# Linear attention in a conv and mixer kernel: keys left unnormalised, K and V per image, jobs of four token tiles

**Trace summary.** How to read it: one execution, slowest core, us unless ns; L and a number is a source line. 1 busy time by engine, 2 the same in 40 slices (tenths; PEclk the granted TensorE clock), 3 DMA queues, 4 the chain that set the end, 5 groups by cost and what they waited for, 6 DMA issues and landing times. The chain is left out here.

```text
span 397.7 us, 6529 instructions; the slowest of 8 cores (389.6 to 397.7 us)
## 1 busy us (share of the span) xinstructions
PE 359.4 (90%) x2458; PEld 232.2 (58%) x2458; DVE 246.8 (62%) x402; ACT 229.1 (58%) x480; POOL 116.4 (29%) x119
## 2 busy tenths in 40 slices
PE   0977899999998968999999989999999879899996
PEld 0666794337996847433454785226997759333332
DVE  0999436886587956689744735886687964511111
ACT  3825745772359906756546534774248935665662
POOL 2799100000001899799900000000000740001000
PEclk9995989999999988699999989999999977699999
DMA  7400056000000000000101106100000000000111
GB/s 191 173 2 0 1 189 145 0 2 2 2 2 1 1 2 0 0 2 1 71 0 46 48 2 144 25 0 2 2 2 0 2 0 2 1 0 2 69 46 48
DMA packets 4606, 12.17 MB, mean 31 GB/s; under 512 B 736, under 2 KB 3424, under 8 KB 4320
## 3 DMA queue, kind: packets, MB, share of 16 engines
q1 hardware_dynamic: 4576, 11.76, 10.0%
HBM read 5.22 MB, written 3.21 MB: 21 GB/s over the span
## 5 line engine op out<-in xcount | busy, mean ns | idle before, releaser
L1286 ACT ACTIVATE big<-ps,up_b 128x448 f32<-128x448 f32 x112 | 62.8, 634 | 42.0 <-PE ps L1103 41.8
L1103 PE MATMUL ps<-u_sb,up_w 64*128 64x448 f32 x224 | 59.7, 611 | 2.6 <-DVE tk L1453 2.6
L1515 POOL MEMSET tk<- 112x8 f32 x14 | 1.6, 112 | 169.3 <-PE ps L1036 169.3
L1118 PE MATMUL ps<-big,kept_w 128*64 128x448 f32 x224 | 47.4, 550 | 0.0
L1330 DVE TENSOR_SCALAR big<-ps,kept_w 128x392 f32<-128x392 f32 (+1 forms) x64 | 37.9, 636 | 11.2 <-PE ps L935 10.4
L1173 ACT ACTIVATE big<-ps,kept_w 128x392 f32<-128x392 f32 (+1 forms) x64 | 34.8, 595 | 15.8 <-PE ps L935 14.2
L1103 PEld LDWEIGHTS ps<-u_sb,up_w 64*128 64x128 f32 x224 | 23.0, 201 | 35.5 <-ACT big L1286 15.0
L474 DVE SCALAR_TENSOR_TENSOR x<-xin,first_w,x 128x880 f32<-128x880 f32 (+6 forms) x21 | 43.1, 2053 | 0.5
L478 DVE TENSOR_REDUCE ln_sum<-sq 112x8 f32<-112x512 f32 x42 | 28.6, 681 | 16.3 <-ACT sq L1261 10.4
L1535 POOL TENSOR_SCALAR ostage<-u_sb,first_w,y_b 128x448 f32<-128x448 f32 x14 | 17.8, 1271 | 55.9 <-DVE u_sb L1463 32.8
L935 PE MATMUL ps<-parts,l_w 32*128 32x392 f32 (+1 forms) x256 | 33.1, 550 | 0.6 <-DMA parts<-parts 0.6
(11 more groups left out here) (147 smaller groups left out, 673.7 us busy)
## 6 DMA issues: line engine op xcount, KB each, us to landing
parts<-parts SPq DMA_DIRECT2D x24, 98.0 KB, 2.2
xin<-in_x_dram SPq DMA_DIRECT2D x1, 1568.0 KB, 9.0
out_dram<-ostage SPq DMA_DIRECT2D x2, 672.0 KB, 3.0
big<-in_prep_dram SPq DMA_DIRECT2D x1, 1089.0 KB, 12.8
xin<-in_x_dram SPq DMA_DIRECT2D x1, 896.0 KB, 7.7
parts<-parts SPq DMA_DIRECT2D x8, 112.0 KB, 2.3
out_dram<-ostage SPq DMA_DIRECT2D x2, 448.0 KB, 2.5
out_dram<-ostage SPq DMA_DIRECT2D x4, 224.0 KB, 1.9
```

The lines of the kernel that those rows point to most:

```text
L1103: pe.matmul(bank(UP_BANKS[job], CH), up_w[rows, u * P:(u + 1) * P], u_sb[rows, c % U_SLOTS, :], start=True, stop=True).then_inc(up_mm, 1)
L1118: mm = pe.matmul(ps[b * C:(b + 1) * C, DOWN_BANKS[c], 0:CH], wt["w_down"][:, u * C:(u + 1) * C], m_hid[:, c % 2, 2 * u + b, :], start=(u = ...
L1286: act.activation(m_hid[:, c % 2, j, :], bank(UP_BANKS[job], CH), ACT.Gelu, bias=up_b[:, j // 2:j // 2 + 1]).then_inc(gelu_out, 1)
```

**Starting point.**

- time, median of 3 runs: 399.63 us (398.93 to 400.7)
- profiled execution: 399.89 us
- its span, slowest core: 397.7 us (cores 389.6 to 397.7)
- PE busy: 359.4 us, 90%
- DVE busy: 246.8 us, 62%
- ACT busy: 229.1 us, 58%
- POOL busy: 116.4 us, 29%

**Reference program.**

```python
def _ln(x, g, b):
    mu = jnp.mean(x, axis=-1, keepdims=True)
    var = jnp.mean((x - mu) ** 2, axis=-1, keepdims=True)
    return (x - mu) * jax.lax.rsqrt(var + EPS) * g + b

x = conv3x3_depthwise(x) + x
x = x + _afno(_ln(x, n1_g, n1_b), ...)      # FFT, block MLP, shrink, inverse FFT
x = _ln(x, n2_g, n2_b)
h = x.reshape(Bx, Hx * Wx, C)               # tokens of an image, C = 64
q, k, v = split(h, wq, bq), split(h, wk, bk), split(h, wv, bv)
k = _ln(k, lnk_g, lnk_b)                    # over the 8 channels of a head
v = _ln(v, lnv_g, lnv_b)
kv = jnp.einsum('bhnd,bhne->bhde', k, v) / N
x = x + (jnp.einsum('bhnd,bhde->bhne', q, kv) merged) @ wo.T + bo
x = _ln(x, n3_g, n3_b)
x = x + gelu(x @ w_up.T + b_up) @ w_down.T + b_down
```

**Change tried.** Keys are no longer scaled. The two deviations of a head are multiplied, and the reciprocal of that product scales V; the bias column of V holds that reciprocal times V's deviation, and the deviations of K ride along as 16 extra columns of the keys. A job is four tiles in two banks, and each image's K and V come from a matmul of 64 rows. The lag between projection and products is three jobs, of four tiles each. GpSimd scales the values of all jobs but the last; the first three projections are issued at every second step of the loop before.

```diff
-KV_JOBS = NT // 2
-KV_AHEAD, KV_LAG = 6, 6
+KV_JOBS = NT // 4
+KV_TILES = 4
+KV_LAG = 3
+KV_X3 = (1, 3, 5)
-VALUES_DVE = tuple(range(0, KV_JOBS, 3)) + (KV_JOBS - 1,)
+VALUES_DVE = (KV_JOBS - 1,)
...
+        def weights(t):
+            return kv_rstd[0:T2, t % 4, :].rearrange("p (s h) -> p s h", h=KH)
+        def stds(t, which):
+            return kk[0:T2, t % 4, 0::2, P + which * KH:P + (which + 1) * KH]
+        def kv_banks(t):
+            return ps[0:T2, 2 * (t % 3):2 * (t % 3) + 2, :]
...
 def kv(t):                                   # TensorE
+    if t < len(KV_X3):
+        pe.wait_ge(x3_out, KV_X3[t])
+    else:
+        pe.wait_ge(x3_out, t + 1)
+        pe.wait_ge(kc_out, t - 2)
+    for s in range(KV_TILES):
+        at = (KV_TILES * t + s) * T2
+        for b in range(2):
+            lanes = slice(b * C, (b + 1) * C)
+            mm = pe.matmul(kv_banks(t)[:, b, s * P:(s + 1) * P], x3[lanes, at:at + T2],
+                           kv_w[lanes, :], start=True, stop=True)
 def kv_products(t):
-    pe.wait_ge(k_hat, t + 1)
+    pe.wait_ge(k_first, t + 1)
     wait_values(pe, t)
+    for s in range(KV_TILES):
+        mm = pe.matmul(bank(6, P + KH), vhat[0:T2, t % 3, s, :], kk[0:T2, t % 4, 2 * s, 0:P + KH], ...)
...
-for t in range(KV_AHEAD, KV_JOBS + KV_LAG):
+for t in range(KV_LAG, KV_JOBS + KV_LAG):
     if t < KV_JOBS:
         kv(t)
     if t >= KV_LAG:
         kv_products(t - KV_LAG)
...
 def kv_copy(t):                              # ScalarE
+    if t >= 4:
+        act.wait_ge(kv_acc, t - 3)
+    act.activation(kk[0:T2, t % 4, :, 0:P]..., kv_banks(t)..., ACT.Copy).then_inc(kc_out, 1)
-for t in range(2, KV_JOBS):
-    if t + 2 < KV_JOBS:
-        kv_square(t + 2)
+for t in range(KV_JOBS):
     kv_deviation(t)
-    if t + 2 < KV_JOBS:
-        kv_copy(t + 2)
+    if t + KV_LAG < KV_JOBS:
+        kv_square(t + KV_LAG)
+        kv_copy(t + KV_LAG)
...
+def kv_product(t):                           # VectorE
+    dve.wait_ge(kv_stdd, t + 1)
+    dve.tensor_tensor(kv_prod[...], stds(t, 0), stds(t, 1), ALU.mult).then_inc(kv_prodd, 1)
+kv_squares_sum(0)
+for t in range(KV_JOBS):
+    if t + 1 < KV_JOBS:
+        kv_squares_sum(t + 1)
+    kv_product(t)
+    kv_inverse(t)
+    if t in VALUES_DVE:
+        values(t)
...
 for t in range(KV_JOBS):                     # GpSimd
     pool.wait_ge(kv_rstdd, t + 1)
     pool.wait_ge(kc_out, t + 1)
     if t >= 3:
         pool.wait_ge(kv_acc, t - 2)
-    pool.tensor_tensor(khat[...], src, by.broadcast_to([T2, 2, P // DH, DH]), ALU.mult).then_inc(k_hat, 1)
+    pool.tensor_tensor(vhat[0:T2, t % 3, :, :]...[:, :, :, 0], weights(t), stds(t, 1), ALU.mult).then_inc(k_first, 1)
     if t not in VALUES_DVE:
         norm_values(pool, t, v_pool)
```

More of the change, by code:

```diff
@@ L83 @@
 HS = 64
+KH = P // DH
+KK = P + 2 * KH
 TAPS = [(dy, dx) for dy in range(3) for dx in range(3) if (dy, dx) != (1, 1)]
@@ L255, in build @@
             ["n1_g", "n1_b", "n2_g", "n2_b", "n3_g", "n3_b", "bq", "bk", "bv", "bo", "lnv_g", "lnv_b", "b_down"])}
-        kv_w = sb("kv_w", [P, 2 * P])
+        kv_w = sb("kv_w", [P, P])
         wo_v, wq_g, gc = sb("wo_v", [P, P]), sb("wq_g", [P, P]), sb("gc", [P, P])
@@ L282, in build @@
         m_hid = big
[L284 to L290, removed]
+        free = big.rearrange("p n u t -> p (n u t)")
+        kk = free[:, 0:4 * 2 * KV_TILES * KK].rearrange("p (j n c) -> p j n c", n=2 * KV_TILES, c=KK)
+        kv_sq = free[:, 4 * 2 * KV_TILES * KK:4 * 2 * KV_TILES * KK + 4 * BANK].rearrange("p (j c) -> p j c", j=2)
+        vhat = sb("vhat", [P, 3, KV_TILES, P])
         sx = sb("sx", [P, 2 * KW * HS])
@@ L296, in build @@
         ln_sum, ln_std, ln_rstd = (sb("ln_" + n, [P, NT * 2]) for n in ("sum", "std", "rstd"))
-        kv_sum, kv_std = (sb("kv_" + n, [P, 2, BANK // DH]) for n in ("sum", "std"))
+        kv_sum = sb("kv_sum", [P, 2, KV_TILES * 2 * KH])
+        kv_prod, kv_rstd = sb("kv_prod", [P, 2, KV_TILES * KH]), sb("kv_rstd", [P, 4, KV_TILES * KH])
         tap_p = sb("tap_p", [P, (NCH - NEXT_DVE) * CH])
-        kv_rstd = sb("kv_rstd", [P, 4, BANK // DH])
         eps = sb("eps", [P, 1])
-        kv_masked, kvt = sb("kv_masked", [P, P]), sb("kvt", [P, P])
+        kv_masked, kv_offset, kvt = sb("kv_masked", [P, P]), sb("kv_offset", [P, P]), sb("kvt", [P, P])
         t1 = sb("t1", [P, P])
@@ L333, in build @@
             sem(n) for n in ("ln2_mm", "ln2_sq", "ln2_sum", "ln2_std", "ln2_rstd", "ln2_out", "x3_mm", "x3_out"))
-        kv_mm, kc_out, kv_sqd, kv_summed, kv_stdd, kv_rstdd, k_hat, kv_acc = (
-            sem(n) for n in ("kv_mm", "kc_out", "kv_sqd", "kv_summed", "kv_stdd", "kv_rstdd", "k_hat", "kv_acc"))
+        kv_mm, kc_out, kv_sqd, kv_summed, kv_stdd, kv_prodd, kv_rstdd, k_first, kv_acc = (
+            sem(n) for n in ("kv_mm", "kc_out", "kv_sqd", "kv_summed", "kv_stdd", "kv_prodd", "kv_rstdd", "k_first", "kv_acc"))
         kvt_ready, kv_chain, t1_mm, t1_out, mix_mm, mix_ready = (
@@ L377, in norm_values @@
         def norm_values(eng, t, done):
-            src, by = head_tiles(t, 1)
+            values = kk[0:T2, t % 4, 1::2, 0:P].rearrange("p s (h d) -> p s h d", d=DH)
             eng.tensor_tensor(vhat[0:T2, t % 3, :, :].rearrange("p s (h d) -> p s h d", d=DH)[:, :, :, 1:],
-                              src[:, :, :, 1:], by.broadcast_to([T2, 2, P // DH, DH - 1]), ALU.mult)\
+                              values[:, :, :, 1:], weights(t).unsqueeze(3).broadcast_to([T2, KV_TILES, KH, DH - 1]), ALU.mult)\
                .then_inc(done, 1)
[L384 to L388, removed]
+        def weights(t):
[4 more added lines that the diff above has]
+            return ps[0:T2, 2 * (t % 3):2 * (t % 3) + 2, :]
         def pair_rows(k):
@@ L585, in _ @@
                 pool.memset(eps[:, :], EPS).then_inc(eps_set, 1)
-                pool.memset(vhat[:, :, :, :], 1.0)
-                pool.memset(khat[:, :, :, :], 1.0)
                 pool.memset(spec[:, :, :, H:HS], 0.0)
@@ L788, in folded_copies @@
                     act.wait_ge(w_fold_mm, 1)
-                    act.activation(kv_w[:, :], ps[:, 3, 0:2 * P], ACT.Copy)
+                    for b in range(2):
+                        lanes = slice(b * C, (b + 1) * C)
+                        act.activation(kv_w[lanes, :].rearrange("p (v c) -> p v c", c=C),
+                                       ps[lanes, 3, 0:2 * P].rearrange("p (v i c) -> p v i c", i=2, c=C)[:, :, b], ACT.Copy)
                     act.activation(gc[:, :], ps[:, 3, 2 * P:3 * P], ACT.Copy)
@@ L1007, in _ @@
                             t = 4 * g + s
-                            mm = pe.transpose(ps[0:DW, g, s * P:(s + 1) * P], sx[:, t * DW:(t + 1) * DW], eye[:, :])
+                            mm = pe.transpose(ps[0:DW, g + 1, s * P:(s + 1) * P], sx[:, t * DW:(t + 1) * DW], eye[:, :])
                         mm.then_inc(vt_mm, 1)
                     def kv(t):
[L1013 to L1019, removed]
+                        if t < len(KV_X3):
[5 more added lines that the diff above has]
+                            at = (KV_TILES * t + s) * T2
+                            for b in range(2):
+                                lanes = slice(b * C, (b + 1) * C)
+                                mm = pe.matmul(kv_banks(t)[:, b, s * P:(s + 1) * P], x3[lanes, at:at + T2],
+                                               kv_w[lanes, :], start=True, stop=True)
                         mm.then_inc(kv_mm, 1)
                     def kv_products(t):
-                        pe.wait_ge(k_hat, t + 1)
+                        pe.wait_ge(k_first, t + 1)
                         wait_values(pe, t)
-                        for s in range(2):
-                            mm = pe.matmul(bank(6, P + 2), vhat[0:T2, t % 3, s, :], khat[0:T2, t % 3, s, :],
-                                           start=(t == 0 and s == 0), stop=(t == KV_JOBS - 1 and s == 1))
+                        for s in range(KV_TILES):
+                            mm = pe.matmul(bank(6, P + KH), vhat[0:T2, t % 3, s, :], kk[0:T2, t % 4, 2 * s, 0:P + KH],
+                                           start=(t == 0 and s == 0), stop=(t == KV_JOBS - 1 and s == KV_TILES - 1))
                         mm.then_inc(kv_acc, 1)
@@ L1035, in _ @@
                             for s in range(4):
-                                mm = pe.matmul(ps[:, t, s * T2:(s + 1) * T2], tk_tile[0:DW, 4 * t + s, :],
+                                mm = pe.matmul(ps[:, t + 1, s * T2:(s + 1) * T2], tk_tile[0:DW, 4 * t + s, :],
                                                wt["k_idft_w"][:, :], start=True, stop=True)
@@ L1043, in _ @@
                                 at = (4 * g + s) * T2
-                                mm = pe.matmul(ps[0:T2, g, s * P:(s + 1) * P], x1[:, at:at + T2],
+                                mm = pe.matmul(ps[0:T2, g + 1, s * P:(s + 1) * P], x1[:, at:at + T2],
                                                wt["k_centre"][:, :], start=True, stop=True)
@@ L1051, in _ @@
```

(70 more changed lines are left out.)

**Forecast.** TensorE and ScalarE were taken to share the limit from K/V projection to mix. The chain's stalls and drain put the last product at 148.4 against 144.4; 3.5 us taken per pair gave 406.5 us, range 401.5 to 411.

**Outcome.** Run time went up by 3.6%.

The changed kernel takes 412.48 us (median of 4 runs, 412.17 to 412.81) against 399.28 us before (median of four runs, one more than in the table above): 1.0356 times as long, 95% interval 1.0299 to 1.0412. It is 13.2 us slower, and the range of the prediction did not hold it.

A forecast was written before the change was run, and what follows sets the result against it.

The forecast's parts named there:

- the stall: K/V projection to mix: ScalarE, with 2.2 us of work meanwhile, stalls about 2.4 us before jobs 4 and 6.
- the sum: Attention stage: first deviation at 128.2, last product at 148.4 against 144.4, so 4 us later per image pair.
- job t+4's projection stands behind job t's products, and the chain between cannot be hidden: TensorE's order: deviation, product, reciprocal, values, products, projection and hand-overs take about 4.6 us; ScalarE has 2.2 us of work.
- the step that took the products at 1.2 to 1.3 us and the projection at 1.0: TensorE, per four tiles: products 1.2 to 1.3 us, projection 1.0 with the two 64-row halves side by side.
- 3.5 us per pair, after a discount for shorter hand-overs: Attention stage: estimated 4 us later per image pair, taken as 3.5 because shorter hand-overs would cut the stall.
- the engines' own work shrinks: Per four tiles: ScalarE 2.2 us, VectorE 1.9, GpSimd 1.3, TensorE's projection 1.0 and products 1.3, all below today's 2.64.

**Why the prediction was wrong.**

The direction and the stall were right; the size was too small, 7 us where 13.2 were measured. The step that failed is the one that took the products and the projection behind TensorE's rest at its full clock: the sum has no term for a lower one.

**The main cause.** With four-tile jobs and a lag of three, TensorE issues the next projection behind products that wait for a long chain: deviation on ScalarE, product and reciprocal on VectorE, values on GpSimd. ScalarE runs dry (4.49 us before the square of job 4), TensorE rests 4.35 us, its clock falls, and the work that everyone waits for then runs at about half speed. Issuing the projection ahead of those products, with nothing else altered, brought the kernel from 412.5 to 404.1 us; keeping TensorE's clock up with useless matmuls, with the order unaltered, to 404.4; the two together to 395.0, and the old kernel took 399.3. In the attention stage itself, the stretch up to the end of the products, cores that kept the full clock show the shares: of the 17.6 us that the changed kernel takes longer than they did in the old one, over both image pairs, the order costs about 8, the low clock that comes of the rests 7.4, and the rest of the change 2.3.

**Right: job t+4's projection stands behind job t's products, and the chain between cannot be hidden.** The prediction summed this chain to 4.6 us from the end of the deviation to the end of the projection, and ScalarE's wait to 2.4 us. In the run in which useless matmuls kept the clock at 1.00 and the order was as changed, the chain took 4.59 us (126.90 to 131.49) and the wait 2.53. The terms came from rows of the old kernel.

**Wrong: the step that took the products at 1.2 to 1.3 us and the projection at 1.0.** These held only while TensorE was kept at work (1.22 and 1.13). In the changed kernel they took 2.26 and 2.05 us after the rest of 4.35, at a granted clock of 0.56, so that the chain took 6.55 us (128.61 to 135.16). The last three jobs' products took 6.17 us together at a clock of 0.50, where one job needs 1.22 at full clock. The Trainium skill, "TensorE: Matmul & The Clock Gate", section "What's actually happening", says that the slow clock is the engine's default and that activity lifts it. The trace agrees: the same shape took 2.26 us behind the rest and 1.22 us behind filled time. A warning stood in the profile before: in the short chain behind the last product, from 144.5 us on, the granted clock was 0.77 (window and length; busy us of PE, PEld, DVE, ACT and POOL; granted clock, DMA share, GB/s).

```profile
144.50:147.20 2.70, 1.29 (x4) 0.80 (x4) 1.16 (x4) 0.00 (x0) 2.51 (x3) 0.77 0.02 6
```

**Wrong: 3.5 us per pair, after a discount for shorter hand-overs.** The sum gave 4 us per pair, and the forecast took 3.5 of them. With the clock kept up and the order as changed, the stage was about 5 us longer than before in either pair. From the first deviation to the end of the last products the prediction had 20.2 us (128.2 to 148.4), and that run took 21.5 (126.41 to 147.90). Its two stalls were much as summed (2.53 and 2.40 us), so the missing 1.3 us lie in the other pieces, the drain (what follows ScalarE's last copy, up to the last product) among them; which one was too short is not shown. The last job's values cannot be all of it. They took 2.37 us on VectorE in the first pair, beside GpSimd's first convolution tap for the next pair, and the last products waited 0.53 us for them; but the old kernel had the same slow values there (below, its two operations together), and the second pair, where no tap ran, is 5 us longer as well.

```profile
141.19 2.37 DVE L380 TENSOR_TENSOR vhat<-big,kv_rstd 112x224 f32<-112x224 f32 x2
...
143.71 0.68 PE L1027 MATMUL ps<-khat,vhat 112*128 112x130 f32 x4 [1.04 <-DVE vhat L380]
```

**Left out: the clock elsewhere.** Inside the attention stage the miss was larger than the total shows, 16.9 us (mean of the cores) where 7 were forecast. Some 4 us came back outside it, which the forecast did not have; they go with the granted clock there and are luck as far as the prediction is concerned.

**Right: the engines' own work shrinks, and it did not shorten the stage.** The two 64-row halves run side by side: four tiles take 1.13 us where two took 1.03, that is 1.8 times as fast. The Trainium skill, "TensorEngine Tiling (Array Packing)", section "Theoretical Speedup", gives up to 2 times where a small dimension is at most 64, as the contraction is here, and the trace agrees within that bound. The reciprocal and GpSimd's key products were saved as priced. The saving did not show in the time once ScalarE and TensorE waited for each other.

**Not settled.** With the projection issued earlier and the clock kept up, the kernel is 1.3% faster than the old one, but its attention stage is 1.0 and 1.3 us longer at full clock, and what it gains outside the stage goes with the granted clock. So no run here shows that the new arithmetic is a gain by itself, and the old kernel with filled rests was not tried.

**What to carry to other kernels.**

Before a pipeline is recut into fewer, larger jobs, write down the in-order stream of each engine and ask what stands ahead of the instruction that feeds the next job: busy time per job can fall on every engine while one wait in front of the feeder sets the pace. Compare the chain from release to feeder with the work that the starved engine has meanwhile. And where the sum shows TensorE resting some microseconds, price what follows the rest at its low clock, or give it other work first. Before a gain outside the changed stage is credited to the change, compare stretches of like granted clock.

**What the runs showed of the hardware.**

- A rest of 3.48 or 4.35 us of TensorE was followed by products at 2.26 us instead of 1.22; rests of 1.09 and 0.78 us, behind fill, were not. Matmuls whose result is thrown away gave 8.1 us on 412.5.
- The same closing stretch took 64.4 us at a granted clock of 1.00, 66.0 at 0.97, 68.4 at 0.93 and 69.7 at 0.91.
- VectorE's scaling of 448 values took 2.37 us while GpSimd multiplied a convolution tap, and 1.10 us in the second pair, where no tap ran (the old kernel's two operations of 224 values: 2.37 and 1.38 us), as this line of the timeline of the kernel after shows:

```profile
335.47 1.10 DVE L381 TENSOR_TENSOR vhat<-big,kv_rstd 112x448 f32<-112x448 f32 x1
```
